# Narrow-head attention: the products of probabilities and values of two units issued together, in every second unit

## The edit

The product of unit n - 2 stood in each unit n. Now a unit with an even number has none, and one with an odd number has two, those of n - 3 and n - 2, one behind the other. The order of all scores, the ring sizes and the work on the other engines are as before.

```diff
                             if h == AT:
-                                if n >= LAG:
-                                    product(q, n - LAG)
-                                elif not known(q, 1):
-                                    product(nxt(q, -1), nu + n - LAG)
+                                for m in (n - LAG - 1, n - LAG) if n % 2 else ():
+                                    if m >= 0:
+                                        product(q, m)
+                                    elif not known(q, 1):
+                                        product(nxt(q, -1), nu + m)
                                 gap(G * n + AT + 1)
```

## The computation

```python
scores = jnp.einsum('bhqd,bhkd->bhqk', q, k) * scale
scores = jnp.where(causal, scores, -jnp.inf)      # not in the first of the three
attn = jax.nn.softmax(scores, axis=-1)
wv = jnp.einsum('bhqk,bhkd->bhqd', attn, v)
```

## Baseline

| what | before |
|---|---|
| time, median of 3 | 2696.72 us |
| profiled execution: its own time | 2692.07 us |
| its span in the trace | 2690.3 us |
| TensorE matmul busy | 2295.6 us (85%) |
| TensorE weight load busy | 1545.2 us (57%) |
| VectorE busy | 1690.2 us (63%) |
| ScalarE busy | 1311.5 us (49%) |
| GpSimd busy | 387.9 us (14%) |
| granted TensorE clock, mean | 0.902 |

### Its profile

The page is one execution under the profiler, slowest core; times in us unless marked ns, Lnnn a source line. Parts: engine busy times, 40 slices in busy tenths (PEclk is TensorE's granted clock), DMA queues, the critical chain, the costliest instruction groups (busy, mean ns, idle before and its releaser), DMA issues. The chain is left out here.

```text
span 2690.3 us, 40342 instructions
## 1 busy us (share of the span) xinstructions
PE 2295.6 (85%) x13236; PEld 1545.2 (57%) x13236; DVE 1690.2 (63%) x4568; ACT 1311.5 (49%) x2682; POOL 387.9 (14%) x420
## 2 busy tenths in 40 slices
PE   3689999996783896693699998897899999999797
PEld 2445555545682775593555555786555555555587
DVE  4588888726455444555577773656777777774555
ACT  2516666765452333363236665323166666667332
POOL 3120000015323003333210001301100000000300
PEclk7759999998895997896769999898699999999899
DMA  2444131003441003252533310101200000100100
GB/s 80 114 109 90 25 49 26 2 3 94 138 136 44 1 0 84 71 171 81 151 49 50 50 26 15 36 0 50 62 18 18 14 15 17 17 18 2 47 1 32
DMA packets 102565, 134.91 MB, mean 50 GB/s; under 512 B 23928, under 2 KB 78712, under 8 KB 102168
## 3 DMA queue, kind: packets, MB, share of 16 engines
q1 hardware_dynamic: 96232, 115.74, 18.9%
q0 software_dynamic: 6144, 16.79, 2.0%
HBM read 84.77 MB, written 51.64 MB: 51 GB/s over the span
## 5 line engine op out<-in xcount | busy, mean ns | idle before, releaser
L990 ACT ACTIVATE a_at_PR<-a_at_s 128x512 f32<-128x512 f32 (+3 forms) x896 | 444.3, 552 | 281.3 <-PE a_at_s L902 214.5
L1015 DVE TENSOR_REDUCE a_at_mxp<-a_at_s 128x1 f32<-128x512 f32 x640 | 405.7, 683 | 76.1 <-PE a_at_s L887 74.8
L990 ACT ACTIVATE b_at_PR<-b_at_s 128x512 f32<-128x512 f32 (+3 forms) x768 | 352.3, 492 | 189.9 <-PE b_at_s L906 128.2
L1012 DVE CUSTOM_DVE_ANT_0 b_at_junk<-b_at_s,b_at_mask 128x128 bf16<-128x128 f32 (+3 forms) x512 | 241.7, 486 | 79.7 <-PE b_at_s L887 76.4
L887 PE MATMUL a_at_s<-a_at_K,a_at_Q 96*128 96x512 f32 (+1 forms) x560 | 234.0, 436 | 1.2 <-DVE a_at_mxp L1012 1.0
L921 PE MATMUL a_at_o<-a_at_PR,a_at_VS 128*32 128x512 f32 (+3 forms) x1792 | 219.6, 562 | 0.0
L902 PE MATMUL a_at_s<-a_at_Q,a_at_K 96*128 96x512 f32 (+2 forms) x560 | 210.4, 394 | 3.9 <-ACT a_at_PR L990 3.6
L1015 DVE TENSOR_REDUCE b_at_mxp<-b_at_s 128x1 f32<-128x512 f32 x256 | 176.3, 689 | 49.3 <-PE b_at_s L887 47.0
L887 PE MATMUL b_at_s<-b_at_K,b_at_Q 96*128 96x512 f32 (+1 forms) x480 | 187.8, 422 | 2.6 <-DVE b_at_mxp L1012 2.3
L887 PE MATMUL a_at_s<-a_K,a_Q 96*128 96x512 f32 (+1 forms) x336 | 153.4, 518 | 33.6 <-SPq L838 31.9
L887 PEld LDWEIGHTS a_at_s<-a_at_K,a_at_Q 96*128 96x128 f32 x560 | 109.9, 200 | 115.4 <-DVE a_at_mxp L1015 67.2
(11 more groups left out here) (354 smaller groups left out, 5124.1 us busy)
## 6 DMA issues: line engine op xcount, KB each, us to landing
m_xb<-xs SPq DMA_DIRECT2D x92, 128.0 KB, 2.2
ys<-m_ysb SPq DMA_DIRECT2D x92, 128.0 KB, 1.7
a_at_Q<-q SPq DMA_DIRECT2D x30, 256.0 KB
a_at_K<-k SPq DMA_DIRECT2D x30, 256.0 KB
xs<-in_moe_w SPq DMA_DIRECT2D x8, 720.0 KB
a_Q<-q SPq DMA_DIRECT2D x18, 256.0 KB
a_K<-k SPq DMA_DIRECT2D x18, 256.0 KB
m_stage<-in_moe_w SPq DMA_DIRECT2D x36, 128.0 KB, 2.4
```

Of the source, the lines that this page charges most:

```text
L990: act.activation(PR[:, n % 4, h, q0:CH], s2[:, bank2(q, n, h), q0:CH], ACT.Exp, scale=scale).then_inc(p_ready, 1)
L1012: dve.tensor_tensor_reduce(junk[:, bank, 0:cols], s1[:, bank, 0:cols], mask[:, CH - cols:CH], 1.0, NEG, ALU.add, ALU.max, to).then_inc(s1_ ...
L1015: dve.tensor_reduce(to, s1[:, bank, 0:cols], AX.X, ALU.max).then_inc(s1_free, 1)
```

## Timing with the edit

Change in run time: +0.44%.

The changed kernel takes 2704.57 us (median of 7, 2701.04 to 2707.06) against 2692.47 us for the kernel before in the same comparison (median of 7, 2688.62 to 2697.30): a ratio of 1.0044, 95% interval 1.0032 to 1.0056. It is slower by about 12 us; 2674 us, a gain, was forecast. The profiled execution took 2704.57 us, with a span of 2702.8 us.

A forecast was written before the change was run, and what follows sets the result against it. TensorE was taken to bound the narrow-head attention stages. Edge savings less maxima stalls gave +6 us without a mask and -29 us in the causal stages, about -23 us: 2674 us, range 2640 to 2712 us.

The forecast's parts named there:

- product edges cost time and a second product in a row saves some of it: Two products in a row on TensorE save about 0.30 us a pair, 62 us at most over 208 pairs.
- the maxima take this back in the stage without a mask: Stage without a mask: VectorE's row maxima stall sixteen scores by about 0.4 us, 64 x 0.1 = +6 us.
- in the two causal stages the stall is only 0.1 us, since masked maxima are narrower: Two causal stages: narrower masked maxima stall TensorE about 0.1 us, leaving 144 x -0.2 = -29 us.
- TensorE bounds the stages, because it is busy 1173.58 of 1202.00 us: Narrow-head attention stages run against TensorE, busy 1173.58 of 1202.00 us, so its own order counts.
- ScalarE does not bind: In the run of sixteen scores, ScalarE, at 0.52 us for one exponential, starts early enough not to bind.
- The strongest way to slower that was named: If causal stages stall 0.4 us too, all 208 pairs lose 0.1 us: about 2718 us; chance of slower 0.27.

## Afterwards

### Why the prediction was wrong

The forecast was a gain of 23 us; the three stages that run the changed code became 8.8 us longer. The main cause of the missing gain: two products in a row mean sixteen scores in a row, of which eight are row scores; VectorE's row maxima cannot follow those through a ring of three banks, and TensorE waits for about as much as the saved product edges are worth. With VectorE's maxima shortened in both kernels (half of each full score tile read, the last 128 columns of each masked one), the same change made the time 35.1 us shorter (2654.75 to 2619.65 us). With ScalarE's exponentials shortened in both, to the first half of their columns, the changed stages stayed as long as the change had made them (steady half quads of 25.08 and 25.58 us without a mask, 25.11 and 25.61 in the changed kernel as it is), but for their ends. What is left as a loss, 8.3 of the 8.8 us, lies at those ends, where ScalarE sets the pace. No run changed the depth of the ring.

A quad is four heads; a half quad is the time from one transpose of its outputs to the next; a pair is two units of a quad, so sixteen scores and two products. A quad has 8 pairs without a mask and 6 with one. What follows is in us a pair, read from the time between like instructions of two quads.

**That product edges cost time and a second product in a row saves some of it: right.** The forecast was 0.30 us a pair, 0.20 for the edges and 0.1 for the overlap of the two products, which cost the queue 1.85 us where two single ones cost 1.98. With short maxima a quad falls by 47.65 - 49.70 = -2.05 us without a mask (0.26 a pair) and by about 32.77 - 34.18 = -1.41 us with one (0.23 a pair). In a pair where nothing else stands between the scores it is more: 5.71 us with the change and short maxima, 6.09 us in the kernel before. Two pairs in eight gain nothing, since there a score waits for ScalarE. The Trainium skill's page "TensorEngine Tiling (Array Packing)", under "Key Properties", says that changing the tiling mode drains TensorE. The trace is in line with it, with a product that starts 0.33 us after the last score where scores start 0.23 us apart; the draining itself it does not show.

**That the maxima take this back in the stage without a mask: right.** A stall of about 0.4 us a pair was worked out, with the eighth row score 3.80 us after the first instead of 3.40. It starts 3.68 us after the first in the changed kernel, and 3.31 us with short maxima. Against the quads with short maxima, taken as TensorE's own pace, the stall is (49.94 - 49.70) / 8 = 0.03 us a pair before and (50.73 - 47.65) / 8 = 0.39 us after. The balance of 0.1 us lost was forecast, and 0.10 us is what the quads show.

**That in the two causal stages the stall is only 0.1 us, since masked maxima are narrower: wrong, and this is the step that took the forecast gain away.** It rested on no row of those stages. Short maxima show (35.10 - 34.18) / 6 = 0.15 us a pair before the change already, and (34.90 - 32.77) / 6 = 0.36 us after. The change adds 0.20 us of stall to a gain of 0.23 us, so a pair wins 0.03 us, not 0.20. Away from the ends of the two stages, about 126 of their 144 pairs, that made -3.9 us where -25 us was forecast: 21 of the 32 us between forecast and outcome. Nearly all the rest lies at the ends of the stages, below. A narrow chunk is cheaper for VectorE, but for TensorE too, and not all chunks are narrow. The changed kernel's timeline of VectorE in the 32-head stage, through one run of scores:

```profile
2066.10 0.69 DVE L1016 TENSOR_REDUCE b_at_mxp<-b_at_s 128x1 f32<-128x512 f32 x1 [1.39 <-PE b_at_s L887]
...
2066.71 0.28 DVE L1013 CUSTOM_DVE_ANT_0 b_at_junk<-b_at_s,b_at_mask 128x128 bf16<-128x128 f32 x1
...
2066.91 0.08 DVE L1013 DVE_READ_ACCUMULATOR2_ANT b_at_mxp<- 128x1 f32 x1
2066.91 0.69 DVE L1016 TENSOR_REDUCE b_at_mxp<-b_at_s 128x1 f32<-128x512 f32 x1
...
2070.71 0.08 DVE L1013 DVE_READ_ACCUMULATOR2_ANT b_at_mxp<- 128x1 f32 x1
```

From 2066.10 to 2070.79 us no row of it has idle time before it but the first: VectorE sets the pace. The second instruction of the masked form, which reads its result, starts together with the next maximum (2066.91) and adds nothing to it.

**That TensorE bounds the stages, because it is busy 1173.58 of 1202.00 us: too simple.** A matmul is shown with 0.50 us where the next starts 0.34 us later, so short waits lie under modelled ends. Shortening VectorE's maxima, with TensorE's work unchanged, took 1.5% off the kernel before (2694.0 to 2654.75 us), 24 us of it in these three stages. The Trainium skill's page "Perfetto Trace Analysis", under "Identifying the Most-Contended Engine", says that matmul busy time is a poor measure of how close a kernel is to its roofline, because pipelined matmuls look smaller in the trace. Here too the busy share misled, but by the opposite error: it is 98% in stretches that held such waits.

**That ScalarE does not bind: right in the steady part, wrong at the end of each stage.** Shorter exponentials left the steady part as it was. In the last three half quads few row scores remain, ScalarE is the limit, and two products leave it idle for 1.41 us a pair where single ones left 0.54 us a unit. That costs 3.9, 2.2 and 2.2 us, 8.3 us in all: most of the 8.8 us by which the three stages grew. The prediction had no term for it. With the exponentials shortened in both kernels this part changed by -0.4 us.

The strongest way to slower that was named, the causal stages stalling by as much as the other one, is nearly what happened: 0.36 us against 0.39 us a pair. Its price was too high, since those stages had 0.15 us of stall before. That the time came out slower at all is due to the ends of the stages, which the prediction did not price: the rest of the three stages balances to +0.5 us.

Of the 12 us, 3 lie ahead of these stages. Their first row score starts at 145.51 us in the profile before and at 148.59 us in the one after, but at 148.63 and 149.32 us in the kernels with shorter maxima or exponentials and the old order of products: so these 3 us are scatter between executions and not an effect of the change.

### What to carry to other kernels

Grouping work on an in-order engine saves its switches, and makes the gaps and the bursts longer for whoever feeds on it: compare the length of the new burst with the depth of each ring at the consumer's pace, in every stage, and in the tail where the balance is another. When a busy share near 100% comes from modelled ends, measure the distances between starts, and ask what a shorter consumer would do, before calling that engine the bound. A term that carries the sum deserves a row of its own; the one guessed without a row was the one that failed.

### What the runs showed of the hardware

Most half quads of one kind repeat within 0.05 us over a stage, and from one kernel to another where the waits are the same, so a distance between like instructions resolves 0.1 us a pair where the whole time scatters by 4 to 9 us.

The granted clock of TensorE can fall in one kernel in a part where it stays full in another. In the changed kernel with short maxima, busy times by engine with the clock as the number after POOL's, for the end of the stage without a mask:

```profile
540.00:545.00 5.00, 4.90 (x24) 1.83 (x24) 0.00 (x0) 3.61 (x9) 0.00 (x0) 1.00 0.01 2
...
548.00:552.00 4.00, 4.00 (x20) 1.08 (x19) 0.88 (x5) 1.49 (x3) 0.00 (x0) 0.61 0.00 0
```

At a mean of 0.61 of 2.4 GHz, so mostly at 1.2 GHz, two products took 2.96 us there (548.82 to 551.78) instead of 1.85. TensorE had waited for ScalarE at several of the scores before (0.22 and 0.48 us in the timeline). In the profile of the changed kernel itself the same part, with the same waits of 0.22 and 0.48 us, kept 1.00, so these waits alone do not explain the fall, and its cause stays open. It enters the comparison of the runs with short maxima only, against the change.
